# First batch loaded in three transfers ahead of everything, its norm three tiles to one, and the last FFN pass by tiles

**Profiler page.** How to read it: one execution, slowest core, us unless ns; L and a number is a source line. 1 busy time by engine, 2 the same in 40 slices (tenths; PEclk the granted TensorE clock), 3 DMA queues, 4 the chain that set the end, 5 groups by cost and what they waited for, 6 DMA issues and landing times.

```text
span 150.0 us, 3621 instructions; the slowest of 8 cores (146.9 to 150.0 us)
## 1 busy us (share of the span) xinstructions
PE 141.0 (94%) x1038; PEld 132.2 (88%) x1038; DVE 120.7 (80%) x276; ACT 101.1 (67%) x173; POOL 65.8 (44%) x61
## 2 busy tenths in 40 slices
PE   6967899999999999989999999999999999999990
PEld 6957589899979999979999998999988999889990
DVE  0169999998985979996988989789887799988674
ACT  2127999999895996205993167694587977799520
POOL 1052768574575660983309637900063603700040
PEclk9999999999999999999999999999999999999999
DMA  2999500000000000000000000000000000007015
GB/s 66 220 339 308 184 11 2 0 4 0 0 2 0 4 2 0 2 4 0 0 4 0 0 2 4 0 0 0 4 2 0 0 7 0 0 26 258 0 70 210
DMA packets 5825, 6.52 MB, mean 43 GB/s; under 512 B 560, under 2 KB 4912, under 8 KB 5808
## 3 DMA queue, kind: packets, MB, share of 16 engines
q1 hardware_dynamic: 5248, 5.90, 12.5%
q10 hardware_dynamic: 560, 0.40, 1.2%
HBM read 4.20 MB, written 2.10 MB: 42 GB/s over the span
## 4 chain that ended last, share of the span: by engine, by line
PE 82%; ACT 4%; DMA 4%; DVE 4%; issue 3%; POOL 1%; DVEq 0%; ACTq 0%; POOLq 0%
PE ps_c L330 12%; PE ps_a L330 11%; PE ps_d L344 8%; PE ps_d L400 7%; PE ps_c L338 6%; PE ps_a L338 6%; PE ps_c L315 5%; PE ps_b L307 4%; DMA res<-in_x 4%; PE ps_b L330 4%; PE ps_a L466 3%; PE ps_b L338 3%; PE ps_c L321 2%; PE ps_a L307 2%; PE ps_b L315 2%
## 5 line engine op out<-in xcount | busy, mean ns | idle before, releaser
L274 POOL TENSOR_TENSOR res<-res,gate 128x512 f32<-128x512 f32 x5 | 7.1, 1421 | 21.1 <-DVE gate L728 21.1
L682 DVE BATCH_NORM_STATS2 stats<-res 128x6 f32<-128x256 f32 x32 | 11.4, 411 | 5.9 <-DMA res<-in_x 5.8
L856 POOL TENSOR_SCALAR neg_mean<-mean_var 128x4 f32<-128x4 f32 x8 | 1.9, 232 | 29.4 <-DVE mean_var L688 29.4
L528 ACT ACTIVATE z_f<-res,shift,rstd 128x256 f32<-128x256 f32 x22 | 11.8, 596 | 2.6 <-POOL shift L862 2.6
L236 POOL TENSOR_TENSOR mix0r_l<-mix0r,mix0r_h 128x1024 fp32r<-128x1024 f32 x4 | 10.0, 2506 | 3.9 <-ACT mix0r_h L564 3.9
L489 PE MATMUL ps_d<-blank 128*128 128x128 f32 x74 | 10.1, 304 | 1.4 <-POOL blank L864 1.4
L400 PE MATMUL ps_d<-z_a 128*128 128x256 f32 (+1 forms) x64 | 11.3, 329 | 0.1
L400 PEld LDWEIGHTS ps_d<-z_a 128*128 128x128 f32 x64 | 10.0, 190 | 1.4 <-issue 0.5
L489 PEld LDWEIGHTS ps_d<-blank 128*128 128x128 f32 x74 | 9.9, 219 | 1.4 <-issue 1.4
L266 POOL TENSOR_TENSOR res<-res,bo_all 128x1024 f32<-128x1024 f32 x4 | 9.5, 2384 | 2.8 <-ACT z_a L528 2.8
L243 DVE TENSOR_TENSOR act_l<-act_k,act_h 128x1024 fp32r<-128x1024 f32 x8 | 9.7, 1214 | 1.3 <-ACT act_k L582 1.3
(11 more groups left out here) (219 smaller groups left out, 508.5 us busy)
## 6 DMA issues: line engine op xcount, KB each, us to landing
res<-in_x SPq DMA_DIRECT2D x7, 256.0 KB, 7.7
out<-res SPq DMA_DIRECT2D x7, 256.0 KB, 2.7
res<-in_x ACTq DMA_DIRECT2D x1, 256.0 KB, 6.2
w_fk<-in_f_wk SPq DMA_DIRECT2D x1, 256.0 KB, 6.6
w_fr<-in_f_wr SPq DMA_DIRECT2D x1, 256.0 KB, 8.5
w_fv<-in_f_wv SPq DMA_DIRECT2D x1, 256.0 KB, 8.0
w_k<-in_wk SPq DMA_DIRECT2D x1, 256.0 KB, 8.1
wq_d<-in_wq SPq DMA_DIRECT2D x1, 256.0 KB, 8.9
```

The lines of the kernel that those rows point to most:

```text
L274: eng.tensor_tensor(stream, stream, gate[q % 2][:, part, :], ALU.add).then_inc(added[ADD_BY[2 * q + h]].sem, 1)
L528: act.activation(z[:, t, :], res[b][:, t, :], ACT.Identity, scale=rstd[n, b][:, t:t + 1], bias=shift[n, b][:, t:t + 1]).then_inc(made.sem, 1)
L682: dve.bn_stats(stats_of[n, b][:, t, :], res[b][:, t, :]).then_inc(stat[n].sem, 1)
```

**Timings so far.**

| | before |
|---|---|
| time, median of 3 (lowest, highest) | 152.05 us (151.5, 153.39) |
| profiled execution: its time | 151.54 us |
| profiled execution: span of the slowest core (core 7) | 150.0 us |
| spans of the 8 cores | 146.9 to 150.0 us |
| TensorE busy | 141.0 us (94%) |
| VectorE busy | 120.7 us (80%) |
| ScalarE busy | 101.1 us (67%) |
| GpSimd busy | 65.8 us (44%) |
| share of TensorE in the chain that ended last | 82% |
| granted TensorE clock, mean of core 7 | 1.000 |

**Computes.**

```python
def _layernorm(x, axis=-1, eps=1e-05):
    m = jnp.mean(x, axis=axis, keepdims=True)
    v = jnp.var(x, axis=axis, keepdims=True)
    return (x - m) / jnp.sqrt(v + eps)

def ffn(x, W_r, W_k, W_v, mu_r, mu_k):
    x_prev = jnp.concatenate([jnp.zeros((B, 1, C), x.dtype), x[:, :-1, :]], axis=1)
    xr = mu_r * x + (1.0 - mu_r) * x_prev
    xk = mu_k * x + (1.0 - mu_k) * x_prev
    r = jax.nn.sigmoid(jnp.einsum('btc,dc->btd', xr, W_r))
    k = jnp.einsum('btc,dc->btd', xk, W_k)
    return r * jnp.einsum('btc,dc->btd', jnp.square(jax.nn.relu(k)), W_v)

x = x + 0.5 * ffn(_layernorm(x), W_r, W_k, W_v, mu_r, mu_k)
x = x + attention(_layernorm(x), Wq, Wk, Wv, Wo, bo)
x = x + 0.5 * ffn(_layernorm(x), W_r, W_k, W_v, mu_r, mu_k)
```

**Modification.**

- The first batch comes in three transfers on SyncE's queue: tiles 0 and 1, tile 2, tile 3. SyncE then waits until all three have landed before it issues any other transfer. Before, SyncE issued half 0 and ScalarE's queue half 1, with the weights and the other batches issued at once behind them.
- The constants are loaded in two parts: the identity first on ScalarE's queue, ahead of mu; the rest on SyncE's queue behind the fourth batch.
- `bn_stats` and `bn_aggr` of batch 0 follow each transfer (`first_stats`). The normalization of pass 0 is three tiles on VectorE and one on ScalarE (before: two and two). On ScalarE it stands ahead of `split_high("fk")`, and the wait for mu moves to the first `scale`.
- `warm(29)` becomes `warm(25)`. GpSimd's `set_heads` goes from behind `split_low("fv")` to behind `root("1", 2)`.
- The last FFN pass makes v, gates, adds and stores one tile at a time (before: two tiles, one, one); its odd tiles use another PSUM tensor; its tanh is in two halves. All other calls keep their order.
- `MIX_HIGH_BY` gives every `mix_high` to ScalarE, as before; the VectorE variant is not called.

```diff
+    FIRST = [slice(0, 2), slice(2, 3), slice(3, 4)]
-    PARTS = [HALVES] * (2 * B - 1) + [[HALVES[0], slice(T - 2, T - 1), slice(T - 1, T)]]
+    PARTS = [HALVES] * (2 * B - 1) + [[slice(t, t + 1) for t in range(T)]]
...
+        def value(q, tiles):
+            alone = q == LAST and tiles.start % 2 == 1
+            return tok(ps_d if alone else PSUM["v", q][0])[:, tiles, :]
...
-            load_x(sp, 0, 0)
+            for p, part in enumerate(FIRST):
+                sp.dma_start(res[0][:, part, :], x_t[0][:, part, :]).then_inc(x_first_in[p].sem, 16)
+            for p in range(len(FIRST)):
+                sp.wait_ge(*x_first_in[p].at(0))
             load_weight("fk", f_wk, raw["fk"])
             load_x(sp, 1, 0); load_x(sp, 1, 1)
...
             load_x(sp, 3, 0); load_x(sp, 3, 1)
+            sp.dma_start(constants[:, P:2 * P + H], masks[:, P:2 * P + H]).then_inc(constants_in.sem, 16)
...
-            warm(29)
-            pe.wait_ge(constants_in.sem, 16)
+            warm(25)
+            pe.wait_ge(ident_in.sem, 16)
...
-            load_x(act, 0, 1)
-            for dst, src, done in ((mu[:, :, :], mu_in, mu_in_done), (constants[:, :], masks, constants_in)):
+            for dst, src, done in ((ident, masks[:, 0:P], ident_in), (mu[:, :, :], mu_in, mu_in_done)):
...
-            act.wait_ge(mu_in_done.sem, 16)
-            split_high("fk"); normalize_f(0, 1); scale(0, "k", 0); scale(0, "k", 1); split_high("fr")
+            normalize_first(); split_high("fk"); scale(0, "k", 0); scale(0, "k", 1); split_high("fr")
...
-            mix_high(7, "r", 1); square_high(7); make_gate(6); square(7); make_gate(7)
+            mix_high(7, "r", 1); square_high(7); make_gate(6); square(7); make_gate(7, 0); make_gate(7, 1)
...
+            def first_stats(p):
+                dve.wait_ge(*x_first_in[p].at(0))
+                for t in range(T)[FIRST[p]]:
+                    dve.bn_stats(stats_of["1", 0][:, t, :], res[0][:, t, :]).then_inc(stat["1"].sem, 1)
+                dve.wait_ge(*stat["1"].at(0, FIRST[p].stop))
+                for t in range(T)[FIRST[p]]:
+                    dve.bn_aggr(mean_var["1", 0][:, t, :], stats_of["1", 0][:, t, :]).then_inc(moment["1"].sem, 1)
+            def normalize_first():
+                dve.wait_ge(*rstd_made["1"].at(0))
+                normalize("1", 0, z_f[0], range(T - 1), z_first_made["dve"])
...
-            stats("1", 0, 0); stats("1", 0, 1); moments("1", 0); one_less_mu(); normalize_f(0, 0); stats("1", 1, 0)
-            stats("1", 1, 1); mix_prev(0, "k", 0); mix_prev(0, "k", 1); moments("1", 1); mix_low(dve, 0, "k")
+            first_stats(0); first_stats(1); first_stats(2); moments("1", 0); one_less_mu(); normalize_first()
+            stats("1", 1, 0); stats("1", 1, 1); mix_prev(0, "k", 0); mix_prev(0, "k", 1); moments("1", 1)
...
-            apply_gate(7, 1); apply_gate(7, 2); add_ffn(dve, 7, 1); add_ffn(dve, 7, 2)
+            add_ffn(dve, 7, 0); apply_gate(7, 1); apply_gate(7, 2); apply_gate(7, 3); add_ffn(dve, 7, 1)
+            add_ffn(dve, 7, 2); add_ffn(dve, 7, 3)
...
-            root("1", 0); split_low(pool, "fk"); root("1", 1); split_low(pool, "fv"); set_heads(); mix_low(pool, 0, "r")
-            root("1", 2); mix_low(pool, 1, "k"); mix_low(pool, 1, "r"); root("a", 0); split_low(pool, "k")
+            root("1", 0); split_low(pool, "fk"); root("1", 1); split_low(pool, "fv"); mix_low(pool, 0, "r")
+            root("1", 2); set_heads(); mix_low(pool, 1, "k"); mix_low(pool, 1, "r"); root("a", 0)
```

More of the change, by code:

```diff
@@ L31 @@
 FFNS = [("1", 0), ("1", 1), ("1", 2), ("1", 3), ("2", 0), ("2", 1), ("2", 2), ("2", 3)]
-NORM_BY = ["dve", "act", "act", "dve", "act", "act", "act", "act", "dve", "act", "act", "dve", "act", "act", "dve", "act"]
+NORM_BY = ["act", "dve", "act", "act", "act", "act", "dve", "act", "act", "dve", "act", "act", "dve", "act"]
 NORM_A_BY = ["dve", "dve", "act", "dve", "dve", "dve", "act", "act"]
+MIX_HIGH_BY = {"k": ["act", "act", "act", "act", "act", "act", "act", "act", "act", "act", "act", "act", "act", "act", "act", "act"],
+               "r": ["act", "act", "act", "act", "act", "act", "act", "act", "act", "act", "act", "act", "act", "act", "act", "act"]}
 MIX_LOW_BY = {"k": ["dve", "pool", "dve", "pool", "pool", "pool", "dve", "dve"], "r": ["pool", "pool", "pool", "pool", "pool", "pool", "pool", "dve"]}
 ACT_LOW_BY = ["dve", "dve", "dve", "dve", "dve", "dve", "dve", "dve"]
-ADD_BY = ["dve", "dve", "pool", "pool", "pool", "dve", "dve", "pool", "dve", "dve", "dve", "dve", "dve", "pool", "dve", "dve", "dve"]
+ADD_BY = ["dve", "dve", "pool", "pool", "pool", "dve", "dve", "pool", "dve", "dve", "dve", "dve", "dve", "pool", "dve", "dve", "dve", "dve"]
 BIAS_BY = ["pool", "pool", "pool", "pool"]
@@ L152, in macaron @@
         d_low, d_high = (ps_d[:, h * S:(h + 1) * S].rearrange("p (n c) -> p n c", n=N) for h in range(2))
-        constants_in, mu_in_done = signal("constants_in", 16), signal("mu_in_done", 16)
+        ident_in, constants_in, mu_in_done = signal("ident_in", 16), signal("constants_in", 16), signal("mu_in_done", 16)
         weight_in = {w: signal(f"weight_in_{w}", 16) for w in ("fk", "fr", "fv", "k", "o", "q", "v")}
@@ L158, in macaron @@
         x_in = [signal(f"x_in{b}", 16) for b in range(2 * B)]
+        x_first_in = [signal(f"x_first_in{p}", 16) for p in range(3)]
         x_stored = signal("x_stored", 16)
@@ L171, in macaron @@
         zf_made = {e: signal(f"zf_made_{e}", T // 2) for e in ("dve", "act")}
+        z_first_made = {e: signal(f"z_first_made_{e}") for e in ("dve", "act")}
         za_made = {e: signal(f"za_made_{e}", T // 2) for e in ("dve", "act")}
@@ L175, in macaron @@
         mixed = {j: signal(f"mixed_{j}", N) for j in "kr"}
-        mixed_h = {j: signal(f"mixed_{j}_h", N) for j in "kr"}
+        mixed_h = {j: {e: signal(f"mixed_{j}_h_{e}") for e in ("dve", "act")} for j in "kr"}
         mixed_l = {j: {e: signal(f"mixed_{j}_l_{e}") for e in ("dve", "pool")} for j in "kr"}
@@ L226, in macaron @@
         block = ctx.enter_context(nc.Block())
+        LAST = 2 * B - 1
+        def value(q, tiles):
+            alone = q == LAST and tiles.start % 2 == 1
+            return tok(ps_d if alone else PSUM["v", q][0])[:, tiles, :]
         def pass_of(n, b):
@@ L234, in mix_low @@
             s = q % 2
-            eng.wait_ge(*mixed_h[j].at(q))
+            eng.wait_ge(*mixed[j].at(q))
+            for c in range(N):
+                eng.wait_ge(*shared_at(mixed_h[j], MIX_HIGH_BY[j], N * q + c))
             eng.tensor_tensor(mix_l[s][j][:, :, :], mix[s][j][:, :, :], mix_h[s][j][:, :, :].bitcast(F32),
@@ L346, in product, with first_at @@
                 return done
+            def first_at(tiles):
+                return z_first_made["dve"].at(tiles - 1) if tiles < T else z_first_made["act"].at(0)
             def turn_f(q, c):
@@ L351, in turn_f @@
                     pe.wait_ge(*freed)
-                turn(ps, z_f[q % 2], lambda h, k: shared_at(zf_made, NORM_BY, 2 * q + h, k), c).then_inc(zt_done.sem, 1)
+                turn(ps, z_f[q % 2], lambda h, k: first_at(2 * h + k) if q == 0 else shared_at(zf_made, NORM_BY, 2 * q - 2 + h, k), c).then_inc(zt_done.sem, 1)
             def k_high(q, c):
@@ L357, in k_high @@
                     pe.wait_ge(*freed)
-                pe.wait_ge(*mixed_h["k"].at(q, c + 1))
+                pe.wait_ge(*shared_at(mixed_h["k"], MIX_HIGH_BY["k"], N * q + c))
                 pe.wait_ge(*w_low_made["fk"].at(0))
@@ L369, in r_high @@
                     pe.wait_ge(*freed)
-                pe.wait_ge(*mixed_h["r"].at(q, c + 1))
+                pe.wait_ge(*shared_at(mixed_h["r"], MIX_HIGH_BY["r"], N * q + c))
                 pe.wait_ge(*w_low_made["fr"].at(0))
@@ L384, in v_high @@
                 pe.wait_ge(*w_low_made["fv"].at(0))
-                tokens_high(ps, WH["fv"], WL["fv"], act_h[q % 2], TILES[h])
+                if q < LAST:
+                    tokens_high(ps, WH["fv"], WL["fv"], act_h[q % 2], TILES[h])
+                    return
+                tile = act_h[q % 2][:, :, h * P:(h + 1) * P]
+                product(value(q, PARTS[q][h])[:, 0, :], [(tile[:, c, :], w[:, c, :]) for c in range(N) for w in (WH["fv"], WL["fv"])],
+                        stop=False)
             def v_low(q, h):
                 pe.wait_ge(*shared_at(act_l_made, ACT_LOW_BY, q))
-                tokens_low(PSUM["v", q][0], WH["fv"], act_l[q % 2], [HALVES[h]], v_done)
+                if q < LAST:
+                    tokens_low(PSUM["v", q][0], WH["fv"], act_l[q % 2], [HALVES[h]], v_done)
+                    return
+                tile = act_l[q % 2][:, :, h * P:(h + 1) * P]
+                product(value(q, PARTS[q][h])[:, 0, :], [(tile[:, c, :], WH["fv"][:, c, :]) for c in range(N)],
+                        start=False).then_inc(v_done.sem, 1)
             def gram(b):
@@ L513, in _ @@
             v_low(6, 0); v_low(6, 1); r_high(7, 0); r_high(7, 1); r_low(7); v_high(7, 0); v_low(7, 0); v_high(7, 1)
```

(129 more changed lines are left out.)

**Forecast.** Behind its start the kernel was taken to be bound by TensorE. Start gains of 2.7 us, less 0.7 us for late data and nothing at the end, made 2.0 us net: 152.05 to 150.0 us, range 148.5 to 152.0 us.

**After the run.** The kernel now needs 0.68% more time.

The changed kernel took 153.24 us (median of 20 executions), the kernel before 152.05 us. The ratio is 1.0068, 95% interval 1.0041 to 1.0095: 0.7% slower, some 1.0 us. The forecast was 150.0 us. Two executions of the changed kernel, of 154.67 and 167.82 us, are left out of the ratio: the longer had two cores at a granted clock near 0.82.

What follows compares the result with a forecast made beforehand.

Steps and rivals of the forecast that it cites:

- 2.7 us gained at the start: Start, before the first real products: earlier last tile, fewer statistics and aggregations behind it and shorter normalization, together 2.7 us.
- First batch 0.9 us earlier: Start: with only the identity and mu beside it, the first batch's last tile lands about 0.9 us earlier.
- Only one statistic and one aggregation behind the last tile, 1.3 us less: Start: behind the last tile about 0.36 and 0.1 us remain in place of 1.41 and 0.39, 1.3 us less.
- Normalization 0.5 us less: Start, VectorE: three normalizations at about 0.4 us take 1.2 us where two took 1.71, 0.5 us less.
- I take 0.7 us back: Start: all else is issued some 5 us later, so second-batch statistics or the split of `fr` wait; 0.7 us lost.
- The sentence on the slower side: Start: second batch lands near 14 us, `mix_prev` starts 1.5 us later, 153.6 us; slower by over 2% had chance 0.06.
- The tail at nothing: End, behind the last product: one gate and three adds again take about 1.5 us, one store more; counted as nothing.

**Why the prediction was wrong.**

The forecast was 2.7 us gained at the start, 0.7 us given back for late data and nothing at the end, 150.0 us in all. Measured were 153.24 us, against 152.05 before.

**The main cause** is SyncE's wait for the first batch. With this wait alone taken out, and all else of the change kept, the kernel took 150.46 us, ratio 0.990 to the kernel before; with it 153.24 us, ratio 1.007. By the two ratios the wait costs 1.7%, 2.5 us, and turns a gain of 1.5 us into a loss of 1.0.

**First batch 0.9 us earlier: right in kind, under-sized.** On the slowest core (core 3 now, core 7 before) it was there at 5.59 us and before at 6.89 us, 1.3 us.

**Only one statistic and one aggregation behind the last tile, 1.3 us less: over-sized.** VectorE was still at the earlier tiles when the last landed; its statistic started at 6.58 us, 1.0 us after the landing. With both terms I counted 2.2 us up to the variance; VectorE began to compute it at 7.40 us where it had at 8.98 us, 1.6 us.

**Normalization 0.5 us less: right, 0.6 measured.** Two tiles took 1.71 us, with the second stretched while GpSimd split a weight; three took 1.08 us. In all the transposes ended 2.35 us earlier (11.02 us, before 13.37 us), where I had summed 2.7.

**"I take 0.7 us back" is the step that failed.** This was the price of issuing everything else later. I had named the right mechanism, that VectorE's statistics of the second batch and ScalarE's split of the weight `fr` would wait for data, and put no row behind its size. They waited 2.18 and 2.19 us, and the first real product, of `k_high`, started at 15.53 us, before at 15.51 us: all 2.35 us were given back. Between 6 and 12 us the slowest core was sent 0.8 MB less than before, and `fr`, issued 4.0 us later, landed 2.5 us later (14.05 against 11.5 us). The sentence on the slower side, 153.6 us, came near the measured time and named the late data, but not by its steps: it had the second batch near 14 us and `mix_prev` 1.5 us later than before, while VectorE could start on the batch's second half at 12.78 us and on `mix_prev` at 13.46 us, before 13.75; what came last was the weight. With both waiting calls moved behind the first mixes the kernel was no faster (153.48 us), as the next calls met the same late data.

**The clock was not in the sum at all.** Behind the gap of 2.73 us ahead of `k_high` TensorE had a granted clock of 0.54 from 15 to 18 us, between its levels of 1.2 and 2.4 GHz. Eight products took 3.54 us instead of about 2.1. Eight more blank products in the gap kept the clock at 1.00 and gave 152.13 us, ratio 1.002, so by the ratios some 0.7 of the 2.5 us are the clock's and the remaining 1.8 or so, which no run isolates, the late data's.

**Which core is the slowest.** I argued from core 7 of the profiled execution. Before, the first batch reached four cores by 4.2 us and four only at 6.6 to 7.7 us, and their first `k_high` were at 12.8 to 13.8 and 15.2 to 15.6 us. The change makes the start of all cores alike, which set the four early cores back by 1.2 to 2.8 us. That used up their lead: core 5 began `k_high` at 15.81 us, where it had at 13.05, kept a clock of 1.00 and still had a span of 150.7 us, 147.4 before and more than the slowest core's 150.0 before. The four late cores gained only 0.05 to 0.85 us at the first `k_high`, and three of these four then worked at a lower clock (0.72 to 0.83 from 12 to 18 us).

**The tail at nothing: right for gate and adds, which take 1.53 us as before, and too low for the whole.** The added store cost 0.16 to 0.18 us in the trace. With the last pass changed alone the kernel took 152.72 us, ratio 1.004 (1.0018 to 1.0062), some 0.6 us more than before, and more than the trace explains. This is open; it doesn't touch the 2.5 us above, as both of those kernels have the new tail. The new start without the wait and with the old tail was not run.

**What to carry to other kernels.**

Transfers held back so that the first one lands sooner all start later, and the gain is only what the first one wins by it. Here, with the wait against without it and in the mean of the eight cores, the first batch landed half a microsecond sooner, and the weight that was needed next was issued 3.3 us later (7.2 against 4.0) and landed 2.2 us later (13.5 against 11.3). It was enough to put the urgent transfer first and let the others queue behind it: with the rest of the change that gave 1.5 us. When a step forecasts that in-order engines "will wait a little", find the landing times of what they wait for in the profile and work out when those land after the change. And give a gap ahead of TensorE a second price, the lower clock behind it.

**What the runs showed of the hardware.**

Without the wait, the order on the queue was nearly enough. The slowest of the three transfers of the first batch landed 3.6 to 5.2 us after its issue over the eight cores (mean 4.4), and with the wait 3.8 to 4.2 us after it (mean 3.9). So what is queued behind them delays them by half a microsecond in the mean, and by up to 1.3 us on single cores. The Trainium skill ("DMA: Bandwidth & Descriptors", Queues, rings and completion order) says that each DMA engine takes its ring's descriptors in order; the small mean difference agrees.

A restarted stream was not even. Core 3 of the changed kernel, 40 slices of 0.75 us from 0 to 30 us:

```profile
GB/s 0 0 19 99 160 354 157 0 44 246 362 213 113 96 208 281 255 280 309 369 333 263 282 269 289 223 200 139 45 27 5 0 0 11 0 0 0 0 0 0
```

The wait leaves an empty slice ahead of 6 us. Then the rate reaches 362 GB/s from 7.5 to 8.25 us, falls to 113 and 96 between 9 and 10.5 us though more is queued, and comes back. The kernel before has a like dip once, at the start (core 7, 87 and 79 GB/s between 4.4 and 5.2 us). What makes it wasn't tried; in the changed kernel all eight cores restart at nearly the same time.

The clock also falls in the kernel before: in 16 of the 22 executions compared beside these runs the slowest core's mean clock was under 0.993, while in its profiled execution no core's was. One profile of a kernel on eight cores can miss what sets its median. With the change but without the wait it was none of four.
